# Row maxima subtracted straight from VectorE's columns by TensorE, and bf16 keys masked by GpSimd

**Profiler page.** The page is one execution under the profiler, slowest core; times in us unless marked ns, Lnnn a source line. Parts: engine busy times, 40 slices in busy tenths (PEclk is TensorE's granted clock), DMA queues, the critical chain, the costliest instruction groups (busy, mean ns, idle before and its releaser), DMA issues.

```text
span 195.0 us, 8989 instructions; the slowest of 8 cores (190.1 to 195.0 us)
## 1 busy us (share of the span) xinstructions
PE 170.6 (87%) x3952; PEld 138.1 (71%) x3952; DVE 137.4 (70%) x306; ACT 114.5 (59%) x245; POOL 112.8 (58%) x137
## 2 busy tenths in 40 slices
PE   7879996888789788899898879989998999998980
PEld 6779874667668666678676658867877878885670
DVE  0003777558346679688999869996997896999782
ACT  3012754745596678896676466846956966662120
POOL 8200355730222127685585758999987985963921
PEclk9979999999999999999999999999999999999997
DMA  7859930000000160121200182314341003010002
GB/s 154 238 164 277 314 138 3 5 5 0 3 0 3 40 125 7 54 67 49 57 3 7 32 246 63 87 34 129 78 151 35 3 7 87 5 32 5 3 3 61
DMA packets 7061, 13.54 MB, mean 69 GB/s; under 512 B 1256, under 2 KB 2800, under 8 KB 7024
## 3 DMA queue, kind: packets, MB, share of 16 engines
q1 hardware_dynamic: 6592, 12.09, 22.1%
q10 hardware_dynamic: 432, 0.88, 1.8%
HBM read 12.67 MB, written 0.30 MB: 67 GB/s over the span
## 4 chain that ended last, share of the span: by engine, by line
PE 55%; DVE 13%; POOL 9%; DMA 8%; issue 7%; ACT 4%; ACTq 1%; DVEq 0%; POOLq 0%
PE proj L324 23%; PE scb L468 6%; POOL maxdiag L1256 5%; DMA xpix<-in_pixels 5%; PE valb L500 4%; PE scb L456 4%; PE mxb L445 3%; DVE rowmax L963 3%; PE valb L488 3%; PE proj L396 3%; DMA gate_all<-gate_dram 3%; DVE rsum L976 2%; PE valb L324 2%; POOL h L1233 2%; ACT VP L765 2%
## 5 line engine op out<-in xcount | busy, mean ns | idle before, releaser
L1256 POOL TENSOR_TENSOR maxdiag<-rowmax,ct 128x288 bf16<-128x288 f32 x72 | 47.7, 683 | 53.3 <-DVE rowmax L963 52.9
L963 DVE TENSOR_REDUCE rowmax<-mxb 128x8 f32<-128x288 f32 x72 | 29.5, 452 | 14.4 <-PE mxb L445 14.0
L976 DVE RECIPROCAL rsum<-valb 128x144 f32<-128x144 f32 x35 | 36.7, 1050 | 3.4 <-PE valb L488 3.1
L774 ACT ACTIVATE probs<-scb 128x576 f32<-128x576 f32 x36 | 23.5, 652 | 26.2 <-PE scb L468 26.1
L324 PE MATMUL proj<-x_hi,w_hi 128*128 128x288 f32 x84 | 27.5, 328 | 3.0 <-DVE gated L1012 0.9
L1247 POOL TENSOR_TENSOR w_lo<-wx,w_hi 128x512 fp32r<-128x512 f32 x21 | 26.5, 1278 | 0.0
L954 DVE TENSOR_SCALAR KM<-kf,ct 128x288 bf16<-128x288 f32 x36 | 23.6, 695 | 4.1 <-ACT kf L712 3.2
L324 PE MATMUL proj<-x_lo,w_hi 128*128 128x288 f32 x84 | 24.8, 295 | 0.0
L468 PE MATMUL scb<-QM,kf 32*36 32x72 f32 x1152 | 24.6, 222 | 0.1
L324 PE MATMUL proj<-x_hi,w_lo 128*128 128x288 f32 x84 | 24.6, 293 | 0.0
L324 PEld LDWEIGHTS proj<-x_hi,w_hi 128*128 128x128 f32 x84 | 15.7, 187 | 9.1 <-issue 4.0
(11 more groups left out here) (164 smaller groups left out, 315.1 us busy)
## 6 DMA issues: line engine op xcount, KB each, us to landing
wx<-in_wqkv SPq DMA_DIRECT2D x15, 256.0 KB, 3.1
wx<-in_wqkv SPq DMA_DIRECT2D x3, 768.0 KB, 10.7
wo<-in_wout SPq DMA_DIRECT2D x8, 256.0 KB, 4.3
gate_all<-gate_dram SPq DMA_DIRECT2D x8, 144.0 KB, 3.5
w<-in_w_attn SPq DMA_DIRECT2D x2, 512.0 KB, 5.5
xpix<-in_pixels ACTq DMA_DIRECT2D x1, 432.0 KB, 9.5
tokw<-in_tok_W SPq DMA_DIRECT2D x1, 384.0 KB, 7.5
ct<-in_table SPq DMA_DIRECT2D x1, 375.0 KB, 9.4
```

What stands on the lines that cost most here:

```text
L774: act_f(probs[:, k % 2].rearrange("p c h t -> p c (h t)"), scb[:, :, 0:NH * T], ACT.Exp, scale=HD ** -0.5)\
L963: v.tensor_reduce(rowmax[:, k % 2, c], mxb[:, c, 0:NH * T].rearrange("p (h t) -> p h t", t=T), AX, ALU.max)\
L976: v.reciprocal(rsum[:, k % 2], (bank[2] if at_end else valb[k % 2])[:, HT:2 * HT]).then_inc(S["rsum_ready"], 1)
L1256: g_.tensor_tensor(maxdiag[:, k % 2, c], rowmax[:, k % 2, c].unsqueeze(2).to_broadcast([P, NH, T]), const("negdiag").unsqueeze(1).to_broad ...
```

**Old kernel.**

| | before |
|---|---|
| median of 3 runs | 196.13 us |
| profiled execution, its time | 197.1 us |
| profiled execution, span of its slowest core | 195.0 us (cores 190.1 to 195.0) |
| TensorE busy | 170.6 us, 87% |
| VectorE busy | 137.4 us, 70% |
| ScalarE busy | 114.5 us, 59% |
| GpSimd busy | 112.8 us, 58% |
| TensorE busy from 160 to 175 us | 15.00 of 15 us |
| chain that ended last | PE 55%, DVE 13%, POOL 9%, DMA 8%, issue 7%, ACT 4% |

**Reference program.**

```python
h = tok(x)                                   # 64 images, T = 36 tokens, D = 256
h = h + attn(layernorm(h))                   # 16 heads of 16, with rope, softmax(q k^T / 4) v
def expert_step(acc, params):                # 8 of them, over x = layernorm(h)
    q, k, v = (heads(x @ w.T + b) for w, b in ((qw, qb_), (kw, kb_), (vw, vb_)))
    p = softmax(q @ k^T * scale, axis=-1)
    return acc + ((p @ v) @ ow.T + ob_) * g[..., None]
h = h + scan(expert_step, gates = top-2 of softmax(router(x)))
```

**Change tried.** TensorE takes each column of maxima (64 queries by 1), repeated 36 times, as the weights of a small matmul whose moving matrix is a fixed 64 x 36 negative diagonal; there is one for each of 8 heads, 2 slots and 2 banks. VectorE writes the maxima in bf16. GpSimd's diagonals are gone. The bf16 keys of steps 2 to 8 are masked by GpSimd and no longer by VectorE; those of steps 0 and 1 stay with VectorE. Two matmuls by zeros write the scores' banks once before the first use.

```diff
@@ constants and tiles
-    put("same_slot", valid[:, None] & valid[None] & (row[:, None] // SLOT == row[None] // SLOT))
...
-        same_slot = sb("same_slot", [P, P], BF16)
+        own_row = sb("own_row", [P, T], BF16)
+        cleared = sb("cleared", [P, NH * T], BF16)
...
-        rowmax = sb("rowmax", [P, 2, 2, NH])
-        maxdiag = sb("maxdiag", [P, 2, 2, NH, T], BF16)
+        rowmax = sb("rowmax", [P, 2, 2, NH], BF16)
@@ TensorE, maxima(s, p)
-                    wait(("q_cast", 1) if (s, p) == (1, 0) else ("q_prep", s * UNITS + part), ("k_prep", s * UNITS + part))
+                    wait(("q_cast", 1) if (s, p) == (1, 0) else ("q_prep", s * UNITS + part),
+                         ("k_prep", s * UNITS + part) if s < 2 else ("k_masked", (s - 1) * UNITS))
@@ TensorE, subtract_maxima(s, p)
                 for c in range(2):
-                    wait(("maxdiag_ready", 2 * k + c + 1))
-                    mm(scb[:, c, 0:NH * T], same_slot[:], maxdiag[:, k % 2, c].rearrange("p h t -> p (h t)"), start=True, stop=False)
+                    wait(("max_ready", 2 * k + c + 1))
+                    for n in range(NH):
+                        for j in range(2):
+                            mm(scb[positions(j), c, n * T:(n + 1) * T], rowmax[slot(j), k % 2, c, n:n + 1].to_broadcast([SLOT, T]),
+                               own_row[slot(j)], start=(n == 0), stop=False)
+
+            def clear_scores():
+
+                for c in range(2):
+                    mm(scb[:, c, 0:NH * T], cleared[:, 0:P], cleared[:], start=True, stop=True)
@@ TensorE, before the first attention
             maxima(0, 0)
+            clear_scores()
@@ VectorE
-            v.tensor_copy(same_slot[:], const("same_slot")).then_inc(S["tiles_ready"], 1)
+            v.tensor_copy(own_row[:], const("negdiag")).then_inc(S["tiles_ready"], 1)
...
             def reduce_max(s, p):
                 k = s * PAIRS + p
                 if k >= 2:
-                    dve.wait_ge(S["maxdiag_ready"], 2 * (k - 1))
+                    dve.wait_ge(S["score_done"], k - 1)
...
-                    if s < LAST and p < 3:
-                        work[p].append(lambda p=p: prepare_k(s + 1, p - 1))
...
-                1: [lambda: prepare_k(2, 0), lambda: normalize(1, 0), router_center, lambda: prepare_k(2, 1)],
+                1: [lambda: normalize(1, 0), router_center],
@@ GpSimd
+            g_.memset(cleared[:], 0.0).then_inc(S["tiles_ready"], 1)
...
+            def mask_k(s, k):
+
+                pool.wait_ge(S["k_kept"], (s - 1) * UNITS + k + 1)
+                for x in range(2):
+                    last = g_.tensor_tensor(KM[:, s % 2, k, x], kf[:, s % 2, k], const("xmask")[:, x:x + 1].to_broadcast([P, TOK]), ALU.mult)
+                last.then_inc(S["k_masked"], 1)
...
-            def spread_max(s, p):
-
-                k = s * PAIRS + p
-                if k >= 2:
-                    pool.wait_ge(S["score_done"], k - 1)
-                for c in range(2):
-                    pool.wait_ge(S["max_ready"], 2 * k + c + 1)
-                    g_.tensor_tensor(maxdiag[:, k % 2, c], rowmax[:, k % 2, c].unsqueeze(2).to_broadcast([P, NH, T]),
-                                     const("negdiag").unsqueeze(1).to_broadcast([P, NH, T]), ALU.mult).then_inc(S["maxdiag_ready"], 1)
-                        spread_max(s, p + 1)
...
             for s in range(1, STEPS):
                 for p in range(PAIRS):
...
+                    if p == 1 and s < LAST:
+                        mask_k(s + 1, 0)
                     if p == 1 and 1 < s < LAST:
                         split_out_w(s - 1)
                     if p == 2 and 1 < s < LAST:
                         split_values(s - 1)
+                    if p == 2 and s < LAST:
+                        mask_k(s + 1, 1)
                     if p == 3 and s + 2 <= LAST:
                         split_w(s + 2, 0)
                         split_w(s + 2, 1)
```

More of the change, by code:

```diff
@@ L56 @@
 _at = 0
-for _n, _w in (("ident", P), ("negdiag", T), ("xmask", 2), ("ones_slot", 32), ("same_slot", P), ("cos", T), ("sin", T),
+for _n, _w in (("ident", P), ("negdiag", T), ("xmask", 2), ("ones_slot", 32), ("cos", T), ("sin", T),
                ("iota", NE), ("eps", 1),
@@ L183, in build @@
             "w_hi_ready w_lo_ready x_hi_ready x_lo_ready wo_hi_ready wo_lo_ready o_hi_ready o_lo_ready "
-            "bias_masked q_done q_cast q_prep k_done k_kept k_prep vt_done vt_ready v_done v_free_0 v_free_1 "
-            "max_mm max_ready maxdiag_ready score_done exp_done pv_done rsum_ready o_ready "
+            "bias_masked q_done q_cast q_prep k_done k_kept k_prep k_masked vt_done vt_ready v_done v_free_0 v_free_1 "
+            "max_mm max_ready score_done exp_done pv_done rsum_ready o_ready "
             "out_done out_read out_added "
@@ L195, in build @@
         block = ctx.enter_context(nc.Block())
-        NTILES = 4
+        NTILES = 5
         LAST = STEPS - 1
@@ L1261, in _ @@
             add_rope(1, 0)
-            spread_max(0, 0)
             add_rope(1, 1)
-            for p in range(1, PAIRS):
-                spread_max(0, p)
             for t in range(3):
                 split_w(2, t)
-            spread_max(1, 0)
             for s in range(1, STEPS):
                 for p in range(PAIRS):
-                    if p + 1 < PAIRS:
-                        spread_max(s, p + 1)
-                    elif s < LAST:
-                        spread_max(s + 1, 0)
                     if s == 3 and p == 0:
```

**After the run.** Change in run time: +7.6%.

The kernel after takes 211.25 us (median of 4 runs, 209.55 to 211.5), the kernel before 196.11 us beside it: a ratio of 1.0757, 95% interval 1.0693 to 1.0822, or about 15 us slower. The forecast was 193.4 us.

The account below looks back on a forecast made before the run. The prediction took TensorE to set the pace from the second expert on: 196.1 + 1.8 + 0.5 - 3.0 - 2.0 = 193.4 us, with 190 to 198 us holding it 8 times in 10.

Parts of the forecast that it names:

- TensorE set the pace: From the second expert on, TensorE sets the pace, so its new instructions' cost decides as much as the waits it loses.
- 1.8 us for its 32 small matmuls a pair: On TensorE, 32 small matmuls replace two wide ones: 0.39 us a pair, 0.05 more, 1.8 us over 36 pairs.
- 0.5 us for fetching their instructions: On TensorE, fetching over two thousand more instructions was to add 0.5 us in all.
- 3.0 us for GpSimd's diagonals: TensorE's 3.6 us idle for GpSimd's diagonals, mostly in the tokens' own attention, was to shrink by 3.0 us.
- 2.0 us for VectorE's relief: VectorE gives up 28 of 36 key maskings, about 19 us; where TensorE waits, as at 100 to 115 us, 2.0 gained.
- The 12 ns apiece: Each small subtracting matmul takes 12 ns, not 10, as only two stand side by side in the array: 0.39 us a pair.
- the 0.34 that the wide ones hold the queue: Before the change, at 119.74 us, two full-width matmuls hold TensorE's queue 0.34 us until the next pair's maxima start.
- Counting what VectorE still owes there: In the tokens' own attention, VectorE's remaining work was allowed for in taking 3.0 us of the 3.6 us idle.
- The way to slower: Small matmuls at about 20 ns apiece, without overlap or singly: 0.64 us a pair, 10.8 us in all; slower overall had 0.24.
- 201.5 us: Whole-kernel time if small matmuls take about 20 ns apiece, after the same gains.
- late key mask: A key mask late in GpSimd's queue, ahead of the next step's maxima, would add to the slower case; no size given.
- 0.695 us a mask: Time of one key masking on VectorE, from the profile before; giving up 28 of 36 frees about 19 us.

**Why the prediction was wrong.**

The prediction had TensorE set the pace, added 1.8 us for its 32 small matmuls a pair and 0.5 us for fetching their instructions, took off 3.0 us for GpSimd's diagonals and 2.0 us for VectorE's relief, and came to 193.4 us. The kernel took 211.25 us, 7.6% over the kernel before.

**The main cause** is the number of small TensorE instructions. With the 32 small matmuls of a pair replaced by two wide ones, and all else as changed, the kernel took 195.25 us, at a ratio of 0.992. The small ones thus cost 16.4 us, in two ways.

- **Instruction blocks arrive late, about 9 to 11 us.** This is the step that failed worst: "I add 0.5 us for fetching over two thousand more instructions". TensorE's instructions come in packets of 256. Its stops at every 256th instruction came to 2.5 us before and 13.6 after, and all 120 of them after, on eight cores, ended 1.2 to 1.6 us after the end of such a packet; no block was entered sooner than that after its packet. Leaving the subtraction as it was and merging other small matmuls, half as many with twice the columns, took them to 2.6 us and the ratio from 1.0757 to 1.0014; the same edit to the kernel before saved only 5.4 us. The profile before had the signs: its chain gave 7% to `issue`, and TensorE already had 2.7 us of such waits. The prediction took the fetch as a small cost in proportion to the count. But the stops came to 2.5 us with 7,904 matmuls and weight loads, 7.0 with 8,916 and 13.6 with 10,068: the kernel before stood near the rate at which blocks arrive.
- **The group of small matmuls, 8.6 us where 1.8 was forecast.** The 12 ns apiece were right: the small matmuls pass at 12.5 ns apiece (two of them every 25 ns), and the 32 of a pair span the 0.39 us that the prediction gave them. Two other terms were left out. First, the prediction set these 0.39 us against the 0.34 that the wide ones hold the queue until the maxima, and of the 0.34 some 0.22 lie between the start of the second wide matmul and the maxima, where a wide one follows another after 0.13. Behind the small ones there is such a wait too, 0.10 us, and it was not counted. Second, the gap between the last projection's start and the first small matmul is 0.22 us where it was 0.13 before the wide ones. The Trainium skill, page "TensorEngine Tiling (Array Packing)", section "Tiling Modes", says that changing the tiling mode drains the array; the 0.09 us agree with that. Together a pair pays 0.24 us and not 0.05.

The two add up to 19.5 us (8.6 + 13.6 - 2.7) and not to 16.4. TensorE's waits for the exponential and the row maxima came to 3.9 us with two wide matmuls and 0.9 with 32 small ones, which would account for the difference; it was not tried by itself.

**The gain was 1.6 us, not 5.0.** This step failed too: it took off 3.0 us for GpSimd's diagonals and 2.0 us for VectorE's relief, and the kernel with two wide matmuls, which keeps both, gained 1.6. The wait for GpSimd's diagonals (3.6 us) did go, but the exponential of the pair before and VectorE's row maxima ended the same waits almost as late, 3.9 us in all. "Counting what VectorE still owes there" left only 0.6 us for this. VectorE's relief of some 18 us brought nothing that could be seen: with the keys back on VectorE the ratio was 1.0735 (1.0605 to 1.0865), against 1.0757. That was tried only with the 32 small matmuls in place, where TensorE is slower; what it is worth without them stays open.

**The way to slower** that the prediction named, load and matmul of one tile in turn or narrow tiles passing singly, at about 20 ns apiece, did not come: they passed at 12.5 ns. Its 201.5 us doesn't follow from its own terms either (196.1 + 10.8 + 0.5 - 5.0 = 202.4), and both lie far under 211.25, for it too had no price for late instruction blocks. Its late key mask did not come: no wait of TensorE for it shows.

**A share of the clock.** Behind the longest stop, 2.92 us, TensorE's granted clock fell from 1.00 to a mean of 0.64 over the next 4 us, which is its lower level, 1.2 GHz, for most of that time; the same projections then start 0.24 us apart and not 0.13. Over the span of the slowest core the mean clock is 0.968, against 0.986 before. That adds to TensorE's 11.2 us of new busy time. An estimate from these numbers bounds it: 0.032 of 209.1 us against 0.014 of 195.0, so some 4 us at most on that core. How much of the 15 us it is on its own was not tried.

**What to carry to other kernels.**

Where TensorE runs thousands of small matmuls, count its instructions per microsecond, and not only its columns: a matmul and its weight load are two instructions, and every 256 of them are a block that has to arrive. Here a block's packet began 1.2 us after the block before was entered, took 1.0 us, and was followed by 1.4 us until the block's first instruction (medians), so that by estimate (their sum) a block passed in under about 3.6 us makes TensorE stop. Look in the trace for stops in the middle of a run of like matmuls, with nothing waited for, at a fixed place modulo 256. Replacing one wide matmul by many small ones to free another engine pays only if that engine's waits are truly last; look at what stands behind them in line. Merging small matmuls so that each has more columns can be worth more than the relief: it gave 2.75% in the kernel before, with altered results, so a form that computes the right thing is still to be found.

**What the runs showed of the hardware.**

A late instruction block needs no traffic on the DMA engines. Around three of the stops of the kernel after, the stretch reads (length, busy us of PE, PEld, DVE, ACT, POOL, clock, DMA share, GB/s):

```profile
113.00:116.00 3.00, 0.08 (x6) 0.06 (x6) 0.63 (x2) 0.00 (x0) 2.13 (x3) 1.00 0.73 211
116.00:120.00 4.00, 4.00 (x118) 3.43 (x118) 2.61 (x5) 1.17 (x2) 0.00 (x0) 0.64 0.29 66
132.00:137.00 5.00, 4.23 (x168) 3.48 (x160) 4.24 (x9) 2.54 (x6) 3.30 (x3) 1.00 0.01 3
```

From 132 to 137 us the queues are all but empty, with 3 GB/s, and two blocks come late all the same, 4.3 us apart (132.60 and 136.87). The longest stop, 2.92 us, does fall where the DMA engines are 73% busy. Its packet began only 5.65 us after TensorE had entered the block before, and then took 0.96 us, so the delay lay ahead of the packet; whether the traffic made it stays open. Near 180 us blocks 3.6 to 3.9 us apart come in time: there the packets began 0.5 to 0.8 us after the block before was entered, where it was 1.4 and 1.9 us for the two late ones at 132.60 and 136.87. What sets a packet's start is not shown.

VectorE's masks of the keys are of one shape throughout, and took very different times (duration in ns, min, median and max); the first row is of the kernel before, the second of the one with the keys back on VectorE but no diagonals on GpSimd:

```profile
L954 DVE TENSOR_SCALAR KM<-kf,ct x36: 358/698/2957, 24.5 to 169.9; 128x288 bf16<-128x288 f32 x36
```

```profile
L963 DVE TENSOR_SCALAR KM<-kf,ct x36: 357/363/1704, 23.3 to 183.1; 128x288 bf16<-128x288 f32 x36
```

The same 36 instructions have half the median once GpSimd's 72 diagonals are gone. Their sum fell much less, from 23.6 to 21.1 us, for nine of them now took 0.9 to 1.7 us. In both kernels a mask is slow only beside GpSimd: on the eight cores of the kernel before, the 72 masks during which GpSimd ran no tensor instruction took 356 to 372 ns, and the 216 beside one had a median of 770. So the 0.695 us a mask that the prediction took from the profile before is the price beside a busy GpSimd, about twice what they take alone.
